# Recurrence in chunks of 64: order of the score and state products, a wide product ahead of each level, near products earlier, key bonus on another engine

## The diff under test

- All score products of a sequence come first, opening the accumulation, and all its state products are added on top later. The order on TensorE is: key-value products of sequence 0, scores of 0, key-value products of 1, states of 0, scores of 1, states of 1.
- Ahead of levels 3, 4 and 5 (half-widths 8, 16, 32) each sequence gets one 128x512 product whose result the level overwrites, issued before the wait for the scaled q and k.
- The near products come right after level 1 of both sequences, then the values of both, then the gates of both; the values go into the gate's PSUM bank.
- The key bonus moves from GpSimd to VectorE, four instructions after each sequence's first scaling of k.

```diff
+        o_part = lambda u, n, t, j: bank[u][O_BANK + n][j * DV:(j + 1) * DV, t * SQ:(t + 1) * SQ]
...
-            def own_bonus(copied, to, of, odd, u, ready):
+            def q_bonus(u):
 
                 for j in range(H):
-                    pool.wait_ge(copied[u], j + 1)
-                    TT(parity(to[:, u, :, j, :])[:, :, :, odd], parity(of[:, u, :, j, :])[:, :, :, odd],
-                       broadcast(bonus[:, j:j + 1].broadcast_to([P, C // 2]), 1, T), ALU.mult).then_inc(ready[u], 1)
+                    pool.wait_ge(q_copied[u], j + 1)
+                    TT(parity(uq[:, u, :, j, :])[:, :, :, EVEN], parity(q[:, u, :, j, :])[:, :, :, EVEN],
+                       broadcast(bonus[:, j:j + 1].broadcast_to([P, C // 2]), 1, T), ALU.mult).then_inc(uq_ready[u], 1)
 
...
             for u in range(U):
                 first_totals(u)
-                own_bonus(q_copied, uq, q, EVEN, u, uq_ready)
-            for u in range(U):
-                own_bonus(k_copied, uk, k, ODD, u, uk_ready)
+                q_bonus(u)
             later_totals(2)
...
             def gate_product(u):
 
+                pe.wait_ge(v_ready[u], 1)
+                mm(bank[u][3], gB, lowrank[:, u, :], start=True, stop=True).then_inc(gB_mm[u], 1)
+
+            def v_products(u):
+
                 pe.wait_ge(k_first[u], 2)
-                pe.wait_ge(gA_ready[u], 1)
-                mm(bank[u][3], gB, lowrank[:, u, :], start=True, stop=True).then_inc(gB_mm[u], 1)
-
-            def v_products(u):
-
-                pe.wait_ge(k_first[u], 3)
                 for t in range(T):
-                    last = mm(bank[u][1][:, t * C:(t + 1) * C], z(u, 3)[:, t * C:(t + 1) * C], vW, start=True, stop=True)
+                    last = mm(bank[u][3][:, t * C:(t + 1) * C], z(u, 3)[:, t * C:(t + 1) * C], vW, start=True, stop=True)
                 last.then_inc(v_mm[u], 1)
...
 
-                pe.wait_ge(v_ready[u], 1)
+                pe.wait_ge(gA_ready[u], 1)
                 pe.wait_ge(uq_ready[u], H)
                 pe.wait_ge(uk_ready[u], H)
                 square_products(product(u, 0, SQ), u, uk,
...
+                else:
                     pe.wait_ge(merged[u], 1)
+                if l > 2:
+                    keep_warm(nc, bank[u][level_bank[l]], x[:, 0:N], 1)
+                if l > 1:
+                    pe.wait_ge(k_scaled[u], l - 1)
+                    pe.wait_ge(q_scaled[u], l - 1)
                 later = lambda t, j, n: q[:, u, t, j, n * SQ:(n + 1) * SQ].rearrange("p (n two h) -> p n two h", two=2, h=h)[:, :, 1, :]
                 square_products(product(u, l), u, k, later).then_inc(level_mm[u], 1)
 
...
-                    pe.wait_ge(q_scaled[u], NL - 1)
+
+            def score_products(u):
+
+                pe.wait_ge(kT_ready[u], T)
+                for n in range(NSQ):
+                    own = slice(n * SQ, (n + 1) * SQ)
                     for t in range(T):
-                        for n in range(NSQ):
-                            own = slice(n * SQ, (n + 1) * SQ)
-                            if NSQ * t + n == 1:
-                                pe.wait_ge(state_step[u], 1)
-                            for j in range(H):
-                                out = B[O_BANK + n][j * DV:(j + 1) * DV, t * SQ:(t + 1) * SQ]
-                                last = mm(out, v[own, u, t, j * DV:(j + 1) * DV], squares(u)[own, t * H + j, :], start=True,
-                                          stop=(NSQ * t + n == 0))
-                                if NSQ * t + n:
-                                    last = mm(out, state_of(u, NSQ * t + n - 1, j), q[:, u, t, j, own], start=False, stop=True)
-                    last.then_inc(o_mm[u], 1)
-                elif s == NL + 5:
-
-                    pe.wait_ge(o_ready[u], 1)
-                    mm(B[2], center, o[:, u, :], start=True, stop=True).then_inc(centered_ready[u], 1)
-                elif s == NL + 6:
-                    pe.wait_ge(square_ready[u], 2)
-                    mm(B[3], mean, square[:, u, :], start=True, stop=True).then_inc(var_ready[u], 1)
-                elif s == NL + 7:
-                    if u == 0:
-                        keep_warm(nc, B[0], x[:, 0:N], 2)
-                    pe.wait_ge(o_step[u], 2)
-                    mm(B[0], oW, o[:, u, :], start=True, stop=True).then_inc(out_mm[u], 1)
+                        for j in range(H):
+                            mm(o_part(u, n, t, j), v[own, u, t, j * DV:(j + 1) * DV], squares(u)[own, t * H + j, :],
+                               start=(t == 0), stop=(NSQ * t + n == 0), skip_group_check=True)
+
+            def state_products(u):
+
+                pe.wait_ge(q_scaled[u], NL - 1)
+                pe.wait_ge(state_step[u], 1)
+                for t in range(T):
+                    for n in range(NSQ):
+                        own = slice(n * SQ, (n + 1) * SQ)
+                        for j in range(H):
+                            if NSQ * t + n:
+                                last = mm(o_part(u, n, t, j), state_of(u, NSQ * t + n - 1, j), q[:, u, t, j, own],
+                                          start=False, stop=True, skip_group_check=True)
+                last.then_inc(o_mm[u], 1)
+
...
                 level_products(u, 1)
+            for u in range(U):
+                near_products(u)
+            for u in range(U):
                 v_products(u)
+            for u in range(U):
                 gate_product(u)
-            for u in range(U):
...
-                in_order_of(last_products, LAST_STEPS[1:3], u)
-            in_order(last_products, LAST_STEPS[3:])
+            for u in range(U):
+                turns(u)
+            key_value_products(0)
+            score_products(0)
+            key_value_products(1)
+            state_products(0)
+            score_products(1)
+            state_products(1)
+            for step in (centre_output, output_variance, output_product):
+                for u in range(U):
+                    step(u)
 
...
 
-            def copy_v_and_gate(u):
+            def copy_v(u):
 
                 act.wait_ge(v_mm[u], 1)
-                A(v[:, u, :, :], chunks(bank[u][1]), ACT.Copy).then_inc(v_ready[u], 1)
+                A(v[:, u, :, :], chunks(bank[u][3]), ACT.Copy).then_inc(v_ready[u], 1)
+
+            def copy_gate(u):
+
                 act.wait_ge(gB_mm[u], 1)
                 A(g[:, u, :], bank[u][3], ACT.Identity, bias=g_b).then_inc(g_ready[u], 1)
...
+
+            def k_bonus(u):
+
+                for j in range(H):
+                    dve.wait_ge(k_copied[u], j + 1)
+                    TS(parity(uk[:, u, :, j, :])[:, :, :, ODD], parity(k[:, u, :, j, :])[:, :, :, ODD], bonus[:, j:j + 1], None,
+                       ALU.mult).then_inc(uk_ready[u], 1)
...
             for u in range(U):
                 first_scaling(k_copied, EVEN, ODD, k, k_first, u)
+                k_bonus(u)
             for u in range(U):
                 scale(u, 1)
```

More of the change, by code:

```diff
@@ L1171, in gate_product @@
             def gate_product(u):
-                pe.wait_ge(k_first[u], 2)
-                pe.wait_ge(gA_ready[u], 1)
+                pe.wait_ge(v_ready[u], 1)
                 mm(bank[u][3], gB, lowrank[:, u, :], start=True, stop=True).then_inc(gB_mm[u], 1)
             def v_products(u):
-                pe.wait_ge(k_first[u], 3)
+                pe.wait_ge(k_first[u], 2)
                 for t in range(T):
-                    last = mm(bank[u][1][:, t * C:(t + 1) * C], z(u, 3)[:, t * C:(t + 1) * C], vW, start=True, stop=True)
+                    last = mm(bank[u][3][:, t * C:(t + 1) * C], z(u, 3)[:, t * C:(t + 1) * C], vW, start=True, stop=True)
                 last.then_inc(v_mm[u], 1)
@@ L1206, in level_products @@
                     pe.wait_ge(k_first[u], H)
[L1207 to L1210, removed]
+                elif l == 2:
                     pe.wait_ge(g_ready[u], 1)
@@ L1213, in level_products, with turns, key_value_products @@
                     pe.wait_ge(merged[u], 2)
-                elif l == 4:
+                else:
                     pe.wait_ge(merged[u], 1)
+                if l > 2:
[3 more added lines that the diff above has]
+                    pe.wait_ge(q_scaled[u], l - 1)
                 later = lambda t, j, n: q[:, u, t, j, n * SQ:(n + 1) * SQ].rearrange("p (n two h) -> p n two h", two=2, h=h)[:, :, 1, :]
                 square_products(product(u, l), u, k, later).then_inc(level_mm[u], 1)
-            def last_products(u, s):
+            def turns(u):
                 B = bank[u]
[L1221 to L1227, removed]
-                        for j in range(H):
[L1229 to L1234, removed]
+                pe.wait_ge(k_scaled[u], NL - 1)
+                pe.wait_ge(merged[u], MASKED)
+                for t in range(T):
+                    if t >= 2:
+                        pe.wait_ge(copied[u], t - 1)
+                    for j in range(H):
```

(62 more changed lines are left out.)

## What the kernel has to compute

```python
def rwkv6_scan(q, k, v, w, u):
    def step(h, xs):
        qi, ki, vi, wi = xs
        kv = ki[..., :, None] * vi[..., None, :]
        oi = jnp.einsum('bhk,bhkv->bhv', qi, h + u[None, :, :, None] * kv)
        h = h * jnp.exp(wi)[..., None] + kv
        return (h, oi)
...
w = -jnp.exp(w)
o = rwkv6_scan(r, k, v, w, bonus)
mu = o.mean(-1, keepdims=True)
var = ((o - mu) ** 2).mean(-1, keepdims=True)
o = (o - mu) * jax.lax.rsqrt(var + EPS) * gn_w + gn_b
o = o * (g * jax.nn.sigmoid(g))
return o @ o_W.T
```

## Baseline

| what | value |
|---|---|
| time, median of 3 (lowest to highest) | 332.71 us (331.17 to 333.3) |
| profiled execution, time and span of its slowest core (core 1) | 333.89 us, 331.3 us |
| spans of the other cores | 320.5 to 328.1 us |
| TensorE busy with matmuls | 296.2 us (89%) |
| VectorE, ScalarE, GpSimd busy | 187.0, 120.6, 88.0 us |
| float32 matmul instructions of the score products (L1254), all in 237 to 277 us | 128, busy 23.5 us |
| the same of the state products (L1257) | 112, busy 23.9 us |
| scalings of q on VectorE (L1509), 10, minimum/median/maximum | 1.218/1.226/3.819 us |
| merges on VectorE (L1524), 6, mean | 0.924 us |

### Its profile

The page is one execution under the profiler, slowest core; times in us unless marked ns, Lnnn a source line. Parts: engine busy times, 40 slices in busy tenths (PEclk is TensorE's granted clock), DMA queues, the critical chain, the costliest instruction groups (busy, mean ns, idle before and its releaser), DMA issues. The chain is left out here.

```text
span 331.3 us, 5578 instructions; the slowest of 8 cores (320.5 to 331.3 us)
## 1 busy us (share of the span) xinstructions
PE 296.2 (89%) x2215; PEld 214.6 (65%) x2215; DVE 187.0 (56%) x313; ACT 120.6 (36%) x268; POOL 88.0 (27%) x98
## 2 busy tenths in 40 slices
PE   8889895899998998797798997999999999888576
PEld 3334764899997996531565797999755554365364
DVE  0794575195794881155877789772300001478993
ACT  2454160155332432074598380244000002364431
POOL 2000005576686753000379940000000000000300
PEclk9988659899999999999599995559555555999879
DMA  6997032111111101400000000000000000000001
GB/s 189 280 327 271 3 97 56 48 32 41 43 43 40 42 33 38 122 1 0 0 0 2 2 4 2 2 2 2 3 0 0 2 0 0 2 1 0 0 0 63
DMA packets 8905, 14.84 MB, mean 45 GB/s; under 512 B 1456, under 2 KB 6544, under 8 KB 8880
## 3 DMA queue, kind: packets, MB, share of 16 engines
q1 hardware_dynamic: 6352, 10.95, 11.0%
q0 software_dynamic: 1472, 3.02, 2.9%
q10 hardware_dynamic: 1056, 0.52, 0.6%
HBM read 11.93 MB, written 2.56 MB: 44 GB/s over the span
## 5 line engine op out<-in xcount | busy, mean ns | idle before, releaser
L612 POOL DMA_INDIRECT moe_picked<-moe_rows_dram,moe_token x23 | 26.0, 1132 | 55.5 <-DVE moe_token L702 49.6
L1189 PEld LDWEIGHTS l1a_quad<-l1a_q_pair,l1a_k_pair 128*64 128x64 f32 x768 | 32.3, 182 | 4.4 <-DVE l1a_k_pair L1511 2.3
L1189 PE MATMUL l1a_quad<-l1a_q_pair,l1a_k_pair 128*64 128x32 f32 (+1 forms) x768 | 32.7, 258 | 2.2 <-DVE l1a_k_pair L1511 2.2
L1702 POOL TENSOR_TENSOR ffn_h<-ffn_v,ffn_scale 128x704 f32<-128x704 f32 x2 | 3.4, 1676 | 117.3 <-DVE ffn_v L201 117.3
L626 POOL DMA_INDIRECT moe_back_dram<-moe_y_rows,moe_dest x23 | 26.8, 1163 | 18.4 <-ACT moe_y_rows L886 14.6
L743 DVE TENSOR_TENSOR moe_h<-moe_b,moe_silu 128x512 f32<-128x512 f32 x23 | 15.7, 682 | 22.3 <-issue 14.1
L804 PE MATMUL moe_b<-moe_picked_t,moe_staged 128*128 128x128 f32 x184 | 25.9, 283 | 1.1 <-issue 1.0
L822 PE MATMUL moe_y<-moe_staged_down,moe_h 128*128 128x128 f32 x184 | 25.0, 276 | 2.1 <-issue 2.0
L812 PE MATMUL moe_b<-moe_picked_t,moe_staged 128*128 128x128 f32 x184 | 24.9, 279 | 0.0
L1538 DVE TENSOR_TENSOR l1a_decay<-l1a_quad,l1a_decay 128x512 f32<-128x512 f32 x2 | 1.4, 691 | 41.0 <-ACT l1a_square L1409 41.0
L804 PEld LDWEIGHTS moe_b<-moe_picked_t,moe_staged 128*128 128x128 f32 x184 | 23.4, 198 | 1.7 <-issue 1.5
(11 more groups left out here) (276 smaller groups left out, 565.7 us busy)
## 6 DMA issues: line engine op xcount, KB each, us to landing
moe_weights<-in_moe_weights SPq DMA_DIRECT2D x8, 768.0 KB, 14.1
l_wide<-in_l_wide SPq DMA_DIRECT2D x1, 856.5 KB, 19.2
x<-in_x SPq DMA_DIRECT2D x2, 256.0 KB, 3.7
moe_rows_dram<-moe_rows SPq DMA_DIRECT2D x2, 256.0 KB, 2.6
moe_back<-moe_back_dram SPq DMA_DIRECT2D x2, 256.0 KB, 4.3
moe_back<-moe_back_dram ACTq DMA_DIRECT2D x2, 256.0 KB, 4.8
out_x<-x SPq DMA_DIRECT2D x4, 128.0 KB, 1.8
moe_picked<-moe_rows_dram,moe_token POOLq DMA_INDIRECT x23
```

The source lines that it names most:

```text
L612: pool.indirect_dma_start(out=picked[:, b, :], out_offset=None, in_=rows_dram, in_offset=bass.IndirectOffsetOnAxis(ap=token[:, b:b + 1], a ...
L1189: last = mm(out[own_square, g, :], keys[:, u, g // H, g % H, own_square], queries(g // H, g % H, n), start=True, stop=True)
```

## Measured

Run time went down by 12.1%.

| what | before | after |
|---|---|---|
| time, median (lowest to highest) | 333.0 us (331.17 to 333.59) | 292.97 us (291.18 to 316.35, 4 runs) |
| ratio, 95% interval | | 0.8788 (0.8729 to 0.8847) |
| span of the profiled execution | 331.3 us (core 1) | 289.3 us (core 5) |
| TensorE busy with matmuls | 296.2 us | 252.5 us |
| products of the output, first to last | 39.7 us | 5.5 us in four pieces |

The execution of 316.35 us was disturbed on one die and is left out of the ratio. The last three rows of the table are differences of start times read from the timelines of all 8 cores. A narrow product is one of the levels' products of 32 or 64 columns (L1187); a centring product is the first product of the normalisation behind the output.

A forecast was written before the change was run, and what follows sets the result against it. TensorE was taken to bound the kernel from 200 us to 277 us of the profiled span. Terms: 332.7 - 29 (output) - 1 (levels) - 1 (front) = 301.7 us, range 295 to 313 us.

The forecast's parts named there:

- the largest term: Output: grouping score and state products by depth cuts 39.7 us to 10.5, removing about 29 us, all on the path.
- The first step that missed: Output, grouped: 128 score instructions take about 5 us, 112 state instructions at 0.04 to 0.06 us about 5.5 us.
- The second step that missed: Levels: wide products likeliest hold the full clock through part of them, 0 to 2 us won.
- The size of a level: Levels: with its wide product at full clock, a level takes 3.0 us in place of 3.45.
- Near products earlier and the bonus on VectorE: Front, ahead of level 2: the 3.82 us scaling ends (median scaling 1.23), value and gate products still precede; 1 us won.
- the sum: Whole kernel: 332.7 - 29 - 1 - 1 = 301.7 us, from output, levels and front.
- The key-value products: Key-value products: 3 us more won if the wide products hold the full clock.
- The way to a slower kernel: State products stay serial at 0.33 us a pair, scores no faster, wide products at half clock: 345 us; chance slower 0.03.

## Review

### Why the prediction got the direction and the largest term but fell short of the gain

**The main cause of the gain is the regrouping of the output products.** Before, score products (values by key-query scores, 64 rows deep) and state products (state by queries, 128 rows deep) alternated on TensorE, 240 instructions in 39.7 us at half clock; grouped by depth they take 5.5 us. With the regrouping and nothing else of the change the kernel took 295.1 us against 331.9 for the kernel before on the same chip. With the products put back by turns, and everything else of the change left, it took 327.9 us in place of 293. It is the change of depth that costs, not the wait of one product for another in the same place of PSUM: alternating without ever writing a neighbour's place still took 0.159 us an instruction, and alternating in the same place with all products 128 rows deep took 0.024. At each change 0.24 us pass from one start to the next, and products of different heads, which otherwise start four at a time, do not overlap. The Trainium skill's page TensorEngine Tiling (Array Packing), section Key Properties, says that changing the tiling mode drains TensorE; these runs agree, 0.165 us an instruction against 0.024.

**The first step that missed is the size of that term.** The forecast left 10.5 us for the grouped products and removed 29; it measured 5.5 and 34.2. The 0.037 us per score instruction was read from ten in a row that took 0.37 us. The ten start within 0.13 us; the other 0.24 us lie between the last of them and the state product behind it, and are the price of the change of depth. Scores in a long row take 0.0145 us each at the full clock and 0.023 at half, states 0.026 to 0.030; the forecast had 0.04 to 0.06 for the states.

**The second step that missed, about as large, is the clock in the levels** (the narrow products ahead of the output, 64 instructions a level and sequence, and the turning of k, its transposition, behind them). The forecast saw the clock fall at a pause of 2.2 us ahead of level 3 and expected the wide products (one 128x512 product ahead of each of the levels 3 to 5 of a sequence) to hold it through part of the levels, for 0 to 2 us. Measured, the clock was 1.00 through all levels on all 8 cores, the last three levels took 17.2 us in place of 20.6 and the turning of k 3.6 in place of 5.0. The size of a level came true (3.04 us measured, 3.0 forecast; six of them at 3.0 in place of 3.45 would have been 2.7 us won, not 2), but its reason did not: the wide products had no part in it. Without them the clock held as well, the recurrence (first narrow product to first centring product) took 53.8 us against 54.1, and the kernel had a ratio of 0.871 (0.8646 to 0.8774) against 0.8788 (0.8729 to 0.8847). Two other edits bear on the clock, and the forecast gave neither a term for it.

The first is the order of the waits ahead of a level. The diff also moves the waits for the scaled q and k behind those for merge and gate. In the kernel with the old front order, the grouped output and no wide products, the new order took 290.6 us against 295.1 with the old one, ratios 0.8758 (0.8677 to 0.8839) and 0.8907 (0.8859 to 0.8955), recurrence 55.7 against 61.2 us. With the output by turns it took 327.8 against 332.95 us, 88.5 against 94.8 us. So it is worth 5 to 6 us there, all of it clock. With the old order all 24 core records of three profiles fall to 0.50 by the start of level 3 or within 3 us of it, and stay there until k is turned. With the new one, without wide products, 12 of 16 fall too, but are back at 1.00 after 3.4 or 6.8 us, and 4 stay at 1.00.

The second is the front order. With the near products (the scores of a token with itself and its neighbour) ahead of the value and gate products, TensorE's pause ahead of level 3 shrinks from 2.3 us to 0.64 (without wide products), and none of 40 core records of five profiles falls in the levels. All five also have the new order of the waits. So the changed kernel may hold its clock by the front order, by the waits or by both; no run has the new front order with the old waits, so this stays open.

**Near products earlier and the bonus on VectorE: forecast 1 us, measured about 2** (recurrence 55.7 against 53.8 us, between kernels without wide products on different chips, so roughly). The larger part, 1.6 us, is the shorter pause ahead of level 3: VectorE merges the near products (2.5 us) ahead of level 2 and no longer beside it, where the merge held up the scaling for level 3. The forecast expected its gain elsewhere, and there it was half right. The scaling of 3.82 us beside GpSimd's totals did become 1.23, but another collision took its place; the stretch from the first narrow product to level 2 went from 12.9 to 12.3 us. These are lines of the changed kernel's timeline:

```profile
178.74 4.59 POOL L1045 TENSOR_TENSOR l1a_totals<-l1a_totals 128x512 f32<-128x512 f32 x8
178.85 3.37 DVE L1513 TENSOR_SCALAR l1a_k_pair<-l1a_k_pair,l_wide 128x256 f32<-128x256 f32 x4
...
182.60 0.64 PE L1168 MATMUL l1a_quad<-l1a_z_last,l_wide 128*64 128x512 f32 x1 [0.85 <-DVE l1a_k_pair L1506]
...
183.47 1.21 DVE L1513 TENSOR_SCALAR l1a_k_pair<-l1a_k_pair,l_wide 128x256 f32<-128x256 f32 x4
```

The key bonus of sequence 0 runs beside the totals on GpSimd and takes 3.37 us for four instructions; that of sequence 1, with GpSimd nearly through, takes 1.21. TensorE waits 0.85 us behind it. In both kernels the slow VectorE instructions ran while GpSimd worked on the totals, but not all that ran then were slow: before, the two scalings behind the one of 3.82 us took 1.31 each. No run moves the totals alone, so this cause is read from the timeline, not shown.

**Left out of the sum:** the normalisation and projection behind the output. They took 11.5 us before, the first of their products at half clock; the clock now comes back sooner, and they take 9.3. They take 9.3 in the kernel with the regrouping alone too, so this belongs to the regrouping. The key-value products, which were to win 3 us if the clock held, won nothing (10.6 us before, 10.7 after, by the medians of the cores), since the clock falls in the middle of them.

**The way to a slower kernel** was state products that stay serial when grouped, and wide products at half clock. The first did not happen at all. The second did, in a kernel with the old front order, the new waits and the wide products: three of its eight cores fell, on one of them a level with its wide product took 5.57 us against 3.04, and the kernel took 296.9 to 305.8 us where the same one without wide products took 288.5 to 291.7. That the wide products did no harm in the changed kernel is luck in the forecast's terms: the clock was up for another reason.

The terms as measured, by the recurrence, each edit added to those before it: regrouping 33.6 us (94.8 to 61.2), waits 5.5 (to 55.7), front order and bonus 1.9 (to 53.8), wide products -0.3 (to 54.1), normalisation 2.2. That is 42.9 us. The times differ by 40 us in the medians and by 42.7 in the two profiled executions (333.9 and 291.2). The forecast had 29 for the regrouping, 0 to 2 for the levels, 1 for the front, and nothing for the normalisation. In another sequence of edits the waits and the front order may share their 7 us otherwise.

### What to carry to other kernels

Group TensorE's products by the shape of the tile they use before anything else is tuned: accumulation allows all of one kind first and the other on top. Price the grouped products from a long row of one shape, not from a few that stand between changes. Look at the pause of TensorE ahead of the stretch whose clock matters, and shorten it before filling it: here moving other work took it from 2.3 to 0.64 us, while the wide products put in for the clock gave nothing, and in another order of the front cost 6 us and more. Read a rewritten function wait by wait: a reordering of waits that looked like tidying was worth 5 us with the old front order, and only a kernel with that edit alone showed it.

### What the runs showed of the hardware that was not expected

- The order of the waits ahead of a group of products changes the granted clock. Where TensorE has to wait for them, the products start 0.05 us after the end of VectorE's last scaling in the old order and 0.10 us after it in the new, and the profile names VectorE as releaser in the old order and "issue" in the new one for most levels. Why the clock comes back in one and not in the other was not found. Level 5 also has one more wait in the new order, long fulfilled, which was not tried by itself.
- A gapless row of narrow products stayed at 0.50 for 20 us (x80 per 4 us, TensorE 4.00 of 4.00 busy), while levels with 0.81 us of pause in every 2.87 stayed at 1.00. The row is gapless because the clock is at half: a level then takes 3.4 us, more than VectorE's 2.87, and 2.06 at the full clock. The Trainium skill's page TensorE: Matmul & The Clock Gate, section What's actually happening, says that "activity releases the throttle". Here 20 us without a pause did not release it.
- TensorE's pause ahead of level 3 was 2.2 to 3.6 us in 40 core records of five kernels with the old front order and no wide products, and 36 of them fell to 0.50 there. With the new front order it was 0.64 us without wide products and at most 0.35 with them, and none of 40 records fell. Four records kept 1.00 behind 2.3 us, so the pause alone does not decide it.
- With the old front order, the new waits and the wide products, three of eight core records fell, for 10, 31 and 34 us, one of them behind a pause of 1.17 us.
- Instructions of one shape that write different groups of 32 partitions start four at a time, the next four 0.107 us later at half clock. A row of eight (four heads, two instructions each) thus takes 0.21 us, where two take 0.35 us when each pair changes the depth.
- Products 128 deep in place of 64 cost next to nothing when this spares the change of depth: 240 instructions in 5.87 us with the deeper scores, 5.5 us grouped. To be used, the added rows would have to hold zeros; here they held the other square's scores.
